# Vision tower block on 8 cores: position matmuls ahead of the tiles, and four quantizing steps moved from VectorE to the pool engine

### Which function is being tuned?

```python
def fp4_quant_dequant(x):                 # blocks of 16 along the last dim
    xb = x.reshape(shape[:-1] + (shape[-1] // 16, 16))
    scale = jnp.maximum(jnp.max(jnp.abs(xb), axis=-1, keepdims=True) / 6.0, 1e-12)
    idx = jnp.searchsorted(_MID, jnp.abs(xb / scale))
    return (_GRID[idx] * jnp.sign(xb / scale) * scale).reshape(shape)

def fp4_linear(x, w):
    return jnp.einsum('bsk,nk->bsn', fp4_quant_dequant(x), fp4_quant_dequant(w))

h = concat([cls, patchify(x) @ W.T + b]) + pos_enc   # (64, 37, 256)
h = h + attention(layernorm(h))                      # time mixing, K, V, R, scan, Wo
u = layernorm(h)
gate, y = fp4_linear(u, w_gate), fp4_linear(u, w_up) # 704 wide
h = h + fp4_linear(silu(gate) * y, w_down)
```

### What does the change do?

The positions are loaded third instead of fifth, as 80 rows of which 74 are used. The position matmuls of all three tiles are issued ahead of the first tile's embedding, into their three banks; 21 filler matmuls before them become 6. For weight part 0, the fused adding on VectorE becomes a raising and an adding, and its back step and dequantizing go to the pool engine. For unit 5, the second half of the down weights, the raising and the adding go to the pool engine too, which had its back step and dequantizing already. The block maximum of part 2 comes after the three statistics steps of tile 0.

```diff
-        pos = sb("pos", [SELECTED, C])
+        pos = sb("pos", [POS_ROWS, C])                 # POS_ROWS = 80
             load_part(0)
             load_part(1)
+            load_positions()
             load_patches(0)
             load_embed(0)
-            load_positions()
             load_embed(1)
@@ pool engine
+            def magic(u):
+                n = rows_of[u]
+                pool.wait_ge(s_q[u], MAGNITUDE)
+                nc.gpsimd.tensor_scalar(q_abs[u][0:n, :], q_abs[u][0:n, :], 1.5 * MAGIC, None,
+                                        ALU.max).then_inc(s_q[u], 1)
             selection()
+            back_by_m(0)
+            dequant(0)
             dequant(1)
...
             dequant(7)
+            magic(5)
+            round_by_m(5)
             back_by_m(5)
             dequant(5)
             round_by_m(10)
@@ VectorE
-            round_fused(0)
+            magic(0)
+            round_by_m(0)
             scaled(1)
-            back_fused(0)
             others()
             round_fused(1)
-            dequant(0)
             back_fused(1)
-            block_max(2)
             embed_stats(0)
             embed_mean(0)
+            embed_variances(0)
+            block_max(2)
             block_scale(2)
-            embed_variances(0)
             block_inverse(2)
...
             scaled(7)
-            magic(5)
-            round_by_m(5)
             round_fused(7)
@@ TensorE
+            def place(j):
+                n, at = COUNT[j], FIRST[j] % T
+                ps, done = take("em", j)
+                pe.wait_ge(s_select, 1)
+                pe.wait_ge(s_par, 16)
+                nc.tensor.matmul(ps[0:n, 0:C], select[:, at:at + n], pos[0:SELECTED, :], start=True, stop=False)
+
             def embed(j):
                 n = COUNT[j]
-                ps, done = take("em", j)
-                if j == 0:
-                    pe.wait_ge(s_select, 1)
-                    pe.wait_ge(s_par, 16)
-                at = FIRST[j] % T
-                nc.tensor.matmul(ps[0:n, 0:C], select[:, at:at + n], pos[:, :], start=True, stop=False)
+                bank, used = bank_of("em", j)
+                ps, done = banks[bank], full[bank]
                 pe.wait_ge(s_x[j], 16)
...
             warm()
-            keep_busy(11, "em", 2)
-            keep_busy(10, "k", 0)
+            keep_busy(6, "em", 2)
+            place(0)
+            place(1)
+            place(2)
             embed(0)
```

More of the change, by code:

```diff
@@ L95 @@
 SELECTED = 2 * T
+POS_ROWS = 80
 SELECT_IMAGES = 4
@@ L1315, in _layout @@
         "w_mix": np.stack([on_contraction(w) for w in att[7:]], axis=1),
-        "positions": np.concatenate([inputs["L0_tok_pos_enc"][0], add]),
+        "positions": np.concatenate([inputs["L0_tok_pos_enc"][0], add, np.zeros((POS_ROWS - SELECTED, C), add.dtype)]),
         "w_gate_up": gate_up.reshape(NU, P, C).transpose(1, 0, 2),
```

### What does the profiler show before the change?

One profiled execution on the slowest core, in us unless ns is written; L12 is line 12 of the kernel. 1 busy time (PEld: TensorE's weight loads), 2 busy tenths in 40 slices (PEclk: granted clock), 3 DMA queues, 4 the chain that ended last, 5 costly groups with the idle time before them and its releaser, 6 DMA issues. The chain is left out here.

```text
span 65.6 us, 1195 instructions; the slowest of 8 cores (65.1 to 65.6 us)
## 1 busy us (share of the span) xinstructions
PE 59.1 (90%) x355; PEld 48.2 (73%) x355; DVE 53.6 (82%) x161; ACT 42.4 (65%) x108; POOL 31.7 (48%) x65
## 2 busy tenths in 40 slices
PE   0799999999999999969979987999999999999920
PEld 0799999878866798859956465789787266888800
DVE  0039899999989999999899997999989899997210
ACT  0761774007879969999999879974734867463100
POOL 5500000019518379817999797159697925700000
PEclk9999999999999999999999999999999999999999
DMA  0598999999951000000000000000000000000221
GB/s 0 178 189 222 298 290 298 327 316 315 347 225 46 0 0 5 0 5 0 5 0 0 0 0 0 10 0 0 0 0 0 0 0 0 0 10 5 69 76 40
DMA packets 2259, 5.38 MB, mean 82 GB/s; under 512 B 410, under 2 KB 972, under 8 KB 2124
## 3 DMA queue, kind: packets, MB, share of 16 engines
q1 hardware_dynamic: 2028, 5.25, 26.9%
q10 hardware_dynamic: 224, 0.04, 0.4%
HBM read 4.99 MB, written 0.30 MB: 81 GB/s over the span
## 5 line engine op out<-in xcount | busy, mean ns | idle before, releaser
L1027 PE MATMUL bank<-ident 128*128 128x128 f32 x74 | 12.2, 335 | 2.4 <-POOL cst L341 2.0
L1027 PEld LDWEIGHTS bank<-ident 128*128 128x128 f32 x74 | 11.7, 247 | 2.7 <-POOL cst L341 2.0
L326 POOL TENSOR_TENSOR gu_nat<-gu_nat,q_scale 128x768 f32<-128x768 f32 (+1 forms) x3 | 4.0, 1349 | 12.0 <-DVE gu_nat L749 11.9
L1047 PE MATMUL bank<-w_t,patch_t 128*111 128x256 f32 (+2 forms) x36 | 8.3, 379 | 0.0
L1128 PE MATMUL bank<-gu_t,x_dqt 128*111 128x512 f32 (+3 forms) x36 | 8.2, 380 | 0.0
L1068 PE MATMUL bank<-mixed,att_t 128*128 128x111 f32 (+1 forms) x48 | 7.0, 299 | 0.5 <-issue 0.5
L703 DVE TENSOR_REDUCE bank<-gu_nat 128x48 f32<-128x768 f32 (+1 forms) x4 | 3.5, 885 | 4.6 <-DMA gu_nat<-in_w_gate_up 4.6
L1128 PEld LDWEIGHTS bank<-gu_t,x_dqt 128*111 128x111 f32 (+1 forms) x36 | 6.2, 178 | 1.4
L1047 PEld LDWEIGHTS bank<-w_t,patch_t 128*111 128x111 f32 (+2 forms) x36 | 6.0, 165 | 1.8
L1068 PEld LDWEIGHTS bank<-mixed,att_t 128*128 128x128 f32 x48 | 6.6, 191 | 0.7 <-issue 0.7
L561 ACT ACTIVATE gu_full<-bank 128x384 f32<-128x384 f32 (+1 forms) x8 | 3.4, 468 | 4.1 <-PE bank L1198 4.1
(11 more groups left out here) (103 smaller groups left out, 139.5 us busy)
## 6 DMA issues: line engine op xcount, KB each, us to landing
gu_nat<-in_w_gate_up SPq DMA_DIRECT2D x3, 384.0 KB, 6.1
att_t<-in_w_mix SPq DMA_DIRECT2D x1, 1024.0 KB, 14.6
w_t<-in_w_embed SPq DMA_DIRECT2D x2, 384.0 KB, 8.8
dn_nat<-in_w_down SPq DMA_DIRECT2D x1, 704.0 KB, 12.7
patch_t<-in_patches SPq DMA_DIRECT2D x1, 363.0 KB, 10.9
patch_t<-in_patches SPq DMA_DIRECT2D x1, 333.0 KB, 7.3
gu_nat<-in_w_gate_up SPq DMA_DIRECT2D x1, 256.0 KB, 14.5
patch_t<-in_patches SPq DMA_DIRECT2D x1, 192.0 KB, 12.6
```

Source lines behind the costliest of these rows:

```text
L326: engine.tensor_tensor(blocks(v), blocks(v), q_scale[u][0:n, :].unsqueeze(2).broadcast_to([n, nb, BLK]), ALU.mult).then_inc(s_q[u], 1)
L1027: nc.tensor.matmul(banks[bank][:, 0:P], ident[:, :], ident[:, :], start=True, stop=True)
L1047: last = nc.tensor.matmul(ps[0:n, 0:C], patch_t[:, at:at + n], w_t[:, c, :], start=False, stop=(c == FC - 1))
```

### What were the times without the change?

| what | before |
|---|---|
| time, median of 3 runs | 67.79 us (67.73 to 67.93) |
| span of the profiled execution, slowest core | 65.6 us (cores 65.1 to 65.6) |
| TensorE matmul busy | 59.1 us (90%) |
| VectorE busy | 53.6 us (82%) |
| ScalarE busy | 42.4 us (65%) |
| pool engine (GpSimd) busy | 31.7 us (48%) |
| read from HBM | 4.99 MB, the last share above a tenth in slice 11 of 40 |

### What was predicted before the run?

The prediction took VectorE to set the pace in front and TensorE to bound the kernel from about 40 us on: 67.79 - 0.7 (earlier gate-up) + 0.4 (later third-tile transpose) = 67.5 us, range 66.8 to 68.2.

### Faster or slower?

Run time went up by 7.3%.

The changed kernel takes 72.78 us where the kernel before takes 67.76 us in the same session: 1.073 times as long (95% interval 1.069 to 1.076), 5.0 us more. The profiled execution took 72.72 us, with a span of 70.9 us on its slowest core against 65.6 us.

What follows compares the result with a forecast made beforehand.

Steps and rivals of the forecast that it cites:

- VectorE loses 1.5 us of work for part 0, so tile 1's statistics come 0.8 us earlier.: Front, VectorE: a back step and multiply replaced by a 0.35 us raising; statistics, at 18.54 us before, about 0.8 us earlier.
- the sum: Whole kernel: 67.79 us, minus 0.7 for an earlier gate-up, plus 0.4 for a later third-tile transpose, gives 67.5 us.
- The pool engine's raising takes 0.8 us, half a two-operand pass.: Down weights on the pool engine: the added raising was estimated at 0.8 us, half of a 1.54 us two-operand pass.
- The third tile's transpose loses 0.4 us.: Late gate-up: the longer pool-engine chain delays tile 2's dequantizing to near 49.4 us; its transpose, due at 49.0, loses 0.4.
- The positions: Front, TensorE: positions should arrive near 7.6 us, with 15 filler pairs dropped, before the first embedding tile near 10.4 us.
- the pause: Front, TensorE: the gap until positions arrive near 7.6 us, expected short, with the faster rate before the first embedding tile.
- the 0.7 us in the sum: Start of the gate-up matmuls on TensorE: claimed about 0.7 us earlier than in the kernel before.
- The strongest way to slower: Pool engine's raising takes 1.5 us or more, front gains only 0.3 us, tile 2's transpose waits until 50.4 us: 68.4 us.

### Why was the prediction wrong?

The prediction was 67.5 us, somewhat faster; measured were 72.78 us, 5.0 us slower. The main cause is the two moves to the pool engine. Its passes hold up VectorE instructions that run beside them, and its raising of the down weights takes 1.98 us where 0.8 was assumed, so that TensorE waits 2.2 us for the third tile. On the slowest core the last result store is issued 5.2 us later than before: 1.5 us from a later start of gate-up, 2.2 us from that wait, 1.6 us from the slower TensorE clock behind it. Moving only the down weights' raising and adding, beside the positions, made the kernel 1.056 times the kernel before (71.34 us). Moving only weight part 0's back step and multiply, beside the positions and the new order, made it 1.027 times (69.34 us). With both moves and the new order around the block maximum undone and the positions kept it was 0.993 times (66.87 us).

- "VectorE loses 1.5 us of work for part 0, so tile 1's statistics come 0.8 us earlier." This step failed first, and in sign. The instructions left VectorE, but the pool-engine passes ran beside its other ones. The fused adding of part 1 took 2.27 us instead of 0.96, a 6-column subtraction (one_minus) 0.98 instead of 0.16, the variance of 2 columns 0.91 instead of 0.22. The statistics came 2.0 us later (20.55 us instead of 18.54) and gate-up 1.3 us later. An unrelated product of 128x768 on the pool engine, put beside the adding in the kernel before, stretched it to 2.25 us by itself and cost 0.7 us. VectorE instructions with one operand in PSUM were not stretched: the scaling of a hidden piece (111x256) that started inside a pool-engine pass took 0.40 us, no longer than a like one outside of such a pass (0.42 us for 121x256). The Trainium skill, "SBUF — State Buffer", section "Who interferes with whom", says that a VectorE instruction with two SBUF inputs contends with a pool-engine instruction that reads SBUF, and that in a contention of the shared port pair the later one blocks fully. The traces agree: the adding started 0.03 us after a pool-engine pass and ended 0.80 us after its end, and the variance ended 0.01 us after the pass that it ran beside.
- The block maximum of part 2 went behind tile 0's three statistics steps, and the sum had no term for it. Steps that wait for one another came to stand side by side, which costs about 0.4 us of the 2.0 us, an estimate: from part 1's back step to the scaling of part 2 VectorE took 3.32 us instead of 2.25, and the stretched variance is 0.7 of that. No run changed this order alone.
- "The pool engine's raising takes 0.8 us, half a two-operand pass." This term was mis-sized: it took 1.98 us for 128x704 bf16, more than the two-operand adding of the same width (1.54 us), where VectorE takes 0.34 us. VectorE ran no instruction with two SBUF operands beside it. The Trainium skill, "GPSIMD Engine Reference", section "Engine selection", has one-input operations at roughly line rate; here the raising took 5.8 times VectorE's time, and the measurement decides.
- "The third tile's transpose loses 0.4 us." The mechanism was right: the pool engine takes its list in order, the raising and adding of the down weights stand ahead of tile 2's multiply, and the transpose reads that. The wait was 2.2 us, 1.8 more. The raising is 1.2 us of this; of the rest, the back step and multiply of the down weights took 1.61 and 1.59 us instead of 1.54 and 1.39 beside VectorE, and the chain began 0.2 us earlier against gate-up instead of 0.4. With the raising alone back on VectorE the wait was 0.30 us and the time 69.75 us, 1.035 times the kernel before; with both steps back the wait was gone.
- Left out of the sum: what TensorE does after a wait. Behind the 2.2 us its granted clock fell to 0.50 (1.2 GHz) on four of the eight cores of the profiled execution, and those end at 70.6 to 70.9 us where the others end at 68.7 to 69.5. Six filler matmuls in the wait kept it at 1.00 there and gave back 1.1 us of the time, with the transpose no earlier and the last result store issued 1.6 us earlier. The Trainium skill, "TensorE: Matmul & The Clock Gate", section "What's actually happening", puts it as "the default state is throttled, and activity releases the throttle". On four cores the trace agrees, with 0.50 behind the idle wait and 1.00 behind the fillers; the other four kept 1.00 behind the same wait.
- The positions: on the slowest core the pause was short and the granted clock behind it 1.00, as forecast, and gate-up came 0.75 us earlier when nothing else was changed. This is near the 0.7 us in the sum by luck: the sum drew it mainly from VectorE's lighter list, and with that list gate-up came 1.3 us later. As time the positions were worth 0.7%, 0.5 us. Part of their gain is lost in five of nine executions, where one or two cores show a mean granted clock of 0.974; these took 66.95 to 67.98 us, the other four 66.56 to 66.78. Where the clock fell in them is not recorded. In the changed kernel with the six fillers in the late wait, a core with the same mean had a granted clock of 0.65 in the front, between 10 and 13 us.
- The strongest way to slower in the prediction named the right place (raising of 1.5 us or more, the transpose at 50.4 us) and gave 68.4 us. It kept a gain in the front, and missed the stretched VectorE instructions and the clock.

In sum, against the kernel with the positions alone: 2.3 us for weight part 0 with the new order, 4.2 us for the down weights' raising and adding, 5.4 us for both.

### What carries over to other kernels?

Before moving a pass to the pool engine, list the VectorE instructions that will run beside it. Those with two SBUF operands, or a plain tensor_scalar in SBUF, can last until the pass ends, however small they are: 6 columns took 0.98 us here, and a raising of 111x256 bf16 took 1.56 us instead of 0.21. Put a duration on each operation from a row of that engine and that operation and type; a fraction of another operation's time is no bound. Where a new wait lands on TensorE, add the cost of slower matmuls behind it (1.6 us here), and look at which unrelated step stands later in the same engine's list.

### What did the runs show of the hardware?

- A raising (tensor_scalar, maximum with a constant) of 128x704 bf16 takes 1.97 to 1.98 us on the pool engine, on all cores of the three kernels that have it there, and 0.33 to 0.34 us on VectorE.
- After the same wait of 2.1 to 2.2 us the granted clock fell on some cores and not on others: core 3 had 0.50 between 54 and 56 us, core 7 kept 1.00.
- In the front of the kernel before, fillers ran at 6 instructions per us between 6 and 7 us and at 12 between 9 and 10 us, while the granted clock is 1.00 in both stretches. What held the rate down was not tested.
